# Four-layer transformer stack on one core: the slots of all stages placed anew

## The diff under test

All slots of all stages get new numbers in all six classes. The numbers of warm-up products, every operation, buffer and wait, and the rules in `stages_of` stay. Several entries are bounded below by those rules: a load of batch b >= 3 by its input buffer, `restack` by the split ahead of it, `values` by the end of the last half of its kind less 2. So -196.8 and -116.9 of `values_a` and -108.4 and -94.1 of `values_b` in the class None all come out as -38, where -35.3 and -34.6 stood. The class None in full, and of the others what moves the start and the end:

```diff
     None: {
-        "load": [-146.7],
-        "prepare_front": [-118, -106.5, -100.7, -95, -90.3],
-        "restack_a": [-93, -57.1],
-        "row_maxima0": [-64, -60, -55, -51, -48.2, -45, -43.2, -35.5, -35.2],
-        "max_rows0": [-26.7, -22.6],
-        "row_maxima1": [-33.3, -32.5, -25.8, -20.5, -15.7, -13.7, -9.2, -6, -6],
-        "max_rows1": [-1.7, 2.2],
-        "values_a": [-35.3, -35.2],
-        "half_norm": [29.9],
-        "middle_front": [37, 38.7, 45, 48, 57.5, 58.5, 62.3, 65, 70, 70.8],
-        "restack_b": [81.3, 92.5],
-        "middle_back": [74, 80, 85, 90, 90, 92.5, 94, 98, 106, 110, 113],
-        "values_b": [-34.6, -34.5],
-        "half_norm_b": [22.4],
-        "finish": [34.5, 35.2, 38.2, 40.5, 44.2, 48.7, 53.2, 53.7, 57, 57, 63.2, 71.5],
+        "load": [-338.5],
+        "prepare_front": [-128.9, -119, -95.6, -94.1, -89.2],
+        "restack_a": [-79.7, -64.3],
+        "row_maxima0": [-64.4, -61.5, -61.3, -54.4, -52.2, -48.9, -42.4, -37.7, -35.4],
+        "max_rows0": [-34.4, -13.1],
+        "row_maxima1": [-31.5, -27.5, -23.2, -22.6, -17.3, -14, -9.6, -5.6, -1],
+        "max_rows1": [0.3, 2],
+        "values_a": [-196.8, -116.9],
+        "half_norm": [34.4],
+        "middle_front": [36, 40.2, 48.3, 51.9, 55.3, 56.2, 64.6, 67.4, 70.2, 72.1],
+        "restack_b": [6.2, 33.6],
+        "middle_back": [73.7, 82.3, 88.5, 89.9, 90.3, 95.1, 96.5, 100.8, 102, 110.4, 113.2],
+        "values_b": [-108.4, -94.1],
+        "half_norm_b": [24.4],
+        "finish": [32.9, 34.7, 37, 37.5, 41.5, 46.4, 49.5, 52, 55.5, 58.5, 66.5, 120.9],
...
     0: {
-        "row_maxima0": [-71.4, -58.5, -49.5, -46.8, -44.9, -40.9, -38.9, -38.2, -38],
-        "row_maxima1": [-34.2, -32, -19.7, -16.5, -15.5, -9.9, -9.5, -7.5, -7.5],
-        "max_rows1": [-2, 6],
+        "row_maxima0": [-97.9, -95.9, -88.1, -78.5, -77.1, -73.7, -72.7, -68, -51.7],
+        "row_maxima1": [-39.8, -28, -22.1, -14.6, -14.3, -4.5, 0.9, 2.1, 3.3],
+        "max_rows1": [3.7, 6.1],
...
     1: {
-        "load": [-75.8],
-        "prepare_front": [-67.5, -55.7, -55.5, -49.3, -47.6],
-        "row_maxima0": [-29, -27.2, -26.5, -25.5, -25, -24.1, -20.8, -17.8, -17.3],
+        "load": [-93],
+        "prepare_front": [-80.3, -66.1, -59.7, -55.8, -51],
+        "row_maxima0": [-32.3, -30.9, -30.1, -29.3, -26.1, -25.9, -23.2, -21, -20.2],
...
     -2: {
-        "finish": [36, 36.3, 38, 47.7, 48, 49.5, 53.5, 57, 58.8, 61.8, 66.5, 66.7],
+        "finish": [32.6, 35.5, 37.5, 39.8, 43, 46.1, 48.9, 65.5, 65.9, 83.4, 87.9, 88.4],
...
     -1: {
-        "restack_b": [73.6, 123.7],
-        "middle_back": [72.6, 73.3, 76.3, 76.8, 80.3, 81.3, 81.5, 82.6, 83.3, 85.3, 85.3],
-        "finish": [38.4, 44, 44.5, 47, 49, 50.7, 58, 60.7, 62, 64, 64.3, 64.7],
+        "restack_b": [32.2, 149.4],
+        "middle_back": [59.1, 62.7, 71.1, 71.7, 74.1, 78.1, 81.7, 86.4, 86.9, 89, 89.3],
+        "finish": [43.6, 48.2, 80.2, 96.7, 100.9, 117, 122.6, 133.7, 146.8, 165.7, 178.9, 202.8],
```

More of the change, by code:

```diff
@@ L56 @@
         "warm": [0, 0, 0, 0, 1, 0, 1, 0, 1, 0, 0, 0, 0, 0, 3, 1, 1, 5, 1, 0, 0, 1],
-        "load": [-135],
-        "prepare_front": [-112.5, -107.8, -106, -106, -100.3],
-        "restack_a": [-51.1, -48],
-        "row_maxima0": [-71.4, -58.5, -49.5, -46.8, -44.9, -40.9, -38.9, -38.2, -38],
-        "max_rows0": [-23.8, -18.5],
-        "row_maxima1": [-34.2, -32, -19.7, -16.5, -15.5, -9.9, -9.5, -7.5, -7.5],
-        "max_rows1": [-2, 6],
[L64 to L71, removed]
+        "load": [-166.6],
+        "prepare_front": [-129, -124.2, -114.7, -112.1, -102.8],
+        "restack_a": [-82, -30.5],
+        "row_maxima0": [-97.9, -95.9, -88.1, -78.5, -77.1, -73.7, -72.7, -68, -51.7],
+        "max_rows0": [-40.5, -27.4],
+        "row_maxima1": [-39.8, -28, -22.1, -14.6, -14.3, -4.5, 0.9, 2.1, 3.3],
+        "max_rows1": [3.7, 6.1],
+        "values_a": [-92.7, -57.5],
+        "half_norm": [26.7],
+        "middle_front": [34.3, 35, 36.5, 41.1, 42.8, 45.4, 48.4, 49.5, 51.3, 52.4],
+        "restack_b": [83.6, 98.2],
+        "middle_back": [61.7, 62.7, 67, 71.4, 73.3, 73.8, 78.3, 82.5, 88, 90.9, 91.5],
+        "values_b": [-38.1, -18.3],
+        "half_norm_b": [25],
+        "finish": [40.9, 41.7, 44.9, 45.8, 47.9, 54.4, 55.1, 59.7, 65.2, 67.4, 89.9, 114.2],
     },
@@ L74 @@
         "warm": [0, 0, 0, 6, 0, 0, 0, 5, 0, 0, 0, 0, 2, 0, 0, 1, 1, 0, 6, 6, 0, 0],
-        "load": [-75.8],
-        "prepare_front": [-67.5, -55.7, -55.5, -49.3, -47.6],
-        "restack_a": [-39.3, -31.5],
-        "row_maxima0": [-29, -27.2, -26.5, -25.5, -25, -24.1, -20.8, -17.8, -17.3],
[L79 to L89, removed]
+        "load": [-93],
+        "prepare_front": [-80.3, -66.1, -59.7, -55.8, -51],
+        "restack_a": [-49.1, -43.6],
+        "row_maxima0": [-32.3, -30.9, -30.1, -29.3, -26.1, -25.9, -23.2, -21, -20.2],
+        "max_rows0": [-19.5, -15.2],
+        "row_maxima1": [-17.3, -15.9, -14.1, -13.7, -13.4, -9.8, -8.1, -7.3, -5.4],
+        "max_rows1": [-4.2, 0.3],
+        "values_a": [-33.4, -23.5],
+        "half_norm": [22.4],
+        "middle_front": [40.4, 48, 48.5, 52.7, 55.3, 59.7, 63.9, 66, 71.1, 71.8],
+        "restack_b": [117.6, 119.3],
+        "middle_back": [75.9, 82.5, 87.5, 91.6, 91.7, 102.4, 103.7, 110, 113.1, 121.4, 125.8],
+        "values_b": [-22, -21.7],
+        "half_norm_b": [25.1],
+        "finish": [32.6, 34.2, 36.6, 37.3, 40, 45.1, 45.6, 50, 55, 59.6, 71.9, 100.2],
     },
@@ L92 @@
         "warm": [0, 0, 0, 0, 0, 0, 0, 0, 4, 2, 0, 0, 1, 0, 0, 0, 0, 6, 0, 0, 0, 2],
[L93 to L107, removed]
+        "load": [-107.2],
+        "prepare_front": [-126, -86.8, -81.8, -74.1, -56.7],
+        "restack_a": [-48.8, -41.9],
+        "row_maxima0": [-37.6, -36.1, -32.6, -27.8, -22.9, -22.9, -22.1, -20.4, -19.5],
+        "max_rows0": [-17.7, -12.8],
+        "row_maxima1": [-19.2, -15.2, -14.1, -9.5, -8.5, -6.2, -3.9, -3.9, -1.1],
+        "max_rows1": [0.5, 3.9],
+        "values_a": [-191.4, -76.2],
+        "half_norm": [35.3],
+        "middle_front": [41.7, 42.5, 49.5, 55.5, 58.7, 61.7, 65.4, 66.1, 69.4, 73.2],
+        "restack_b": [125, 170.1],
+        "middle_back": [78, 82.6, 90.1, 98, 98.1, 99.8, 99.8, 104.4, 109.1, 112.9, 116.8],
+        "values_b": [-59.7, -48.4],
+        "half_norm_b": [23.1],
+        "finish": [42.5, 44.6, 47.2, 48.1, 53.4, 56.1, 58.1, 60.5, 65.9, 70.2, 71.4, 105.8],
     },
@@ L110 @@
         "warm": [0, 0, 0, 0, 0, 0, 0, 1, 3, 0, 0, 0, 0, 0, 2, 2, 0, 0, 0, 0, 0, 0],
[L111 to L124, removed]
-        "finish": [36, 36.3, 38, 47.7, 48, 49.5, 53.5, 57, 58.8, 61.8, 66.5, 66.7],
+        "load": [-136.9],
+        "prepare_front": [-155, -117.5, -96, -93.8, -89],
+        "restack_a": [-72.8, -46.9],
+        "row_maxima0": [-67, -64.7, -60.5, -59.1, -56.4, -54.3, -51.8, -51.8, -51.2],
+        "max_rows0": [-45.8, -24],
+        "row_maxima1": [-42.8, -41.2, -34.9, -32.4, -23, -19.4, -16.6, -10.7, -6.1],
+        "max_rows1": [-2, 8],
+        "values_a": [-205.1, -113.8],
+        "half_norm": [29.4],
+        "middle_front": [34.2, 36.2, 42, 47.8, 54.8, 59.5, 63.1, 66.3, 70, 72.9],
+        "restack_b": [105.7, 148.8],
+        "middle_back": [76.2, 83.1, 83.9, 88.1, 89.4, 90.6, 96.9, 98, 100.5, 101.4, 101.5],
+        "values_b": [-79.6, -18.7],
+        "half_norm_b": [31.4],
+        "finish": [32.6, 35.5, 37.5, 39.8, 43, 46.1, 48.9, 65.5, 65.9, 83.4, 87.9, 88.4],
     },
@@ L128 @@
         "warm": [0, 0, 0, 0, 0, 0, 0, 0, 1, 0, 0, 0, 4, 0, 5, 1, 0, 0, 10, 10, 1, 0],
[L129 to L138, removed]
-        "restack_b": [73.6, 123.7],
-        "middle_back": [72.6, 73.3, 76.3, 76.8, 80.3, 81.3, 81.5, 82.6, 83.3, 85.3, 85.3],
-        "values_b": [-47.9, -11.3],
-        "half_norm_b": [25.4],
-        "finish": [38.4, 44, 44.5, 47, 49, 50.7, 58, 60.7, 62, 64, 64.3, 64.7],
+        "load": [-114.6],
+        "prepare_front": [-120.9, -97.7, -95.9, -82.7, -79.3],
+        "restack_a": [-129.9, -114.9],
+        "row_maxima0": [-63.8, -60.7, -60.3, -57.2, -56.2, -54.3, -52.3, -46, -42.3],
+        "max_rows0": [-19.6, -10.7],
+        "row_maxima1": [-41.1, -36, -34.5, -32.4, -25.9, -17.1, -13.9, -6.9, -4.1],
+        "max_rows1": [-0.4, 2.3],
+        "values_a": [-66.8, -63.2],
+        "half_norm": [34.5],
+        "middle_front": [36.4, 42.9, 42.9, 45.1, 46.6, 51.6, 52.8, 54.8, 55.7, 57.9],
+        "restack_b": [32.2, 149.4],
+        "middle_back": [59.1, 62.7, 71.1, 71.7, 74.1, 78.1, 81.7, 86.4, 86.9, 89, 89.3],
+        "values_b": [-12.3, -8.4],
+        "half_norm_b": [19.2],
+        "finish": [43.6, 48.2, 80.2, 96.7, 100.9, 117, 122.6, 133.7, 146.8, 165.7, 178.9, 202.8],
     },
```

## What the kernel has to compute

```python
def attn_a(x):   # k_eff, v_eff: products of the weights alone
    c_kv = x @ W_dkv.T
    q = (x @ W_dq.T @ W_uq.T).reshape(B, T, 16, 8)
    q_lat = einsum('bqhd,hdl->bhql', q, k_eff)
    p = softmax(causal(einsum('bhql,bkl->bhqk', q_lat, c_kv) / sqrt(8)))
    y_lat = einsum('bhqk,bkl->bhql', p, c_kv)
    return einsum('bhql,hld->bqhd', y_lat, v_eff).reshape(B, T, C)

def ffn(x):      # x_prev: the token before
    xr, xk = (mu * x + (1 - mu) * x_prev for mu in (mu_r, mu_k))
    return sigmoid(xr @ W_r) * (square(relu(xk @ W_k)) @ W_v)

def attn_b(x):
    q, k, v = heads(x @ Wq), heads(x @ Wk), heads(x @ Wv)
    return merge(softmax(causal(8.0 * l2norm(q) @ l2norm(k).T)) @ v) @ Wo

x = x + attn_a(layernorm(x)); x = x + ffn(layernorm(x))
x = x + attn_b(layernorm(x)); x = x + ffn(layernorm(x))
```

## Where the time went without the edit

| what | value |
|---|---|
| median of three runs | 1028.55 us (1026.61 to 1030.89) |
| span of the profiled execution | 1027.0 us |
| TensorE busy | 927.4 us (90%) |
| VectorE busy | 848.6 us (83%) |
| ScalarE busy | 762.6 us (74%) |
| GpSimd busy | 279.0 us (27%) |
| the chain that ended last | PE 46%, DVE 29%, ACT 14%, issue 6% |

### Profiler output for the unedited kernel

One profiled execution on the slowest core, in us unless ns is written; L12 is line 12 of the kernel. 1 busy time (PEld: TensorE's weight loads), 2 busy tenths in 40 slices (PEclk: granted clock), 3 DMA queues, 4 the chain that ended last, 5 costly groups with the idle time before them and its releaser, 6 DMA issues.

```text
span 1027.0 us, 43853 instructions
## 1 busy us (share of the span) xinstructions
PE 927.4 (90%) x19167; PEld 520.2 (51%) x19167; DVE 848.6 (83%) x2117; ACT 762.6 (74%) x1042; POOL 279.0 (27%) x261
## 2 busy tenths in 40 slices
PE   3788889999999999999999999999989999999797
PEld 1434545555555555554555555454545445555455
DVE  3978978999798898989898988989898987965644
ACT  2166577778877788888878788887878778888782
POOL 6101223223133132323233232323232132223211
PEclk8689999999999999999999999999999999999999
DMA  5355333356426172734527181634627071505130
GB/s 140 70 122 114 91 110 95 90 141 165 109 89 181 41 202 46 190 74 127 146 74 194 43 204 44 185 79 107 167 81 191 23 208 35 134 6 135 44 95 22
DMA packets 94384, 113.37 MB, mean 110 GB/s; under 512 B 15216, under 2 KB 81904, under 8 KB 94192
## 3 DMA queue, kind: packets, MB, share of 16 engines
q1 hardware_dynamic: 94192, 110.56, 41.3%
HBM read 55.22 MB, written 54.53 MB: 107 GB/s over the span
## 4 chain that ended last, share of the span: by engine, by line
PE 46%; DVE 29%; ACT 14%; issue 6%; DMA 2%; SPq 1%; POOL 1%; DVEq 0%; POOLq 0%; ACTq 0%
PE acc L748 17%; DVE rowmax L1105 12%; PE pool L609 10%; PE pool L731 9%; ACT prob L954 7%; PE pool L660 3%; PE pool L624 3%; DVE ssum L1227 2%; PE pool L676 2%; ACT vals_a L940 1%; DVE stats L1051 1%; DVE xn L1063 1%; ACT vals_b L940 1%; DVE rest_q L1076 1%; DVE step_r L1247 1%
## 5 line engine op out<-in xcount | busy, mean ns | idle before, releaser
L954 ACT ACTIVATE prob<-pool 128x1024 f32<-128x1024 f32 x576 | 567.9, 1034 | 111.2 <-PE pool L676 107.9
L1105 DVE TENSOR_REDUCE rowmax<-pool 128x2 f32<-128x1024 f32 (+7 forms) x480 | 357.0, 792 | 40.5 <-PE pool L676 38.4
L748 PE MATMUL acc<-prob,vals_a 128*32 128x64 f32 (+7 forms) x2048 | 164.8, 415 | 0.0
L748 PE MATMUL acc<-prob,vals_b 128*32 128x512 f32 (+7 forms) x2048 | 161.1, 413 | 3.1 <-issue 1.7
L660 PE MATMUL pool<-stack_ka,stack_qa 48*64 48x512 bf16 (+7 forms) x2048 | 116.8, 296 | 36.7 <-DVE rowmax L1105 11.8
L676 PE MATMUL pool<-mask_t,ident_b 64*64 64x128 bf16 (+1 forms) x2304 | 129.8, 213 | 1.3 <-issue 1.2
L731 PE MATMUL pool<-stack_qa,stack_ka 51*64 51x512 bf16 (+7 forms) x2048 | 109.9, 293 | 17.3 <-DVE rowmax L1105 8.3
L731 PE MATMUL pool<-stack_qb,stack_kb 48*64 48x512 bf16 (+7 forms) x2048 | 108.6, 292 | 7.8 <-DVE rowmax L1105 4.8
L1344 POOL TENSOR_TENSOR rstd<-mv,minus_half 128x4 f32<-128x4 f32 x64 | 65.5, 1023 | 151.9 <-DVE mv L1058 151.9
L660 PEld LDWEIGHTS pool<-stack_ka,stack_qa 48*64 48x64 bf16 x2048 | 43.2, 107 | 98.6 <-issue 49.8
L1356 POOL TENSOR_TENSOR parts_q<-rest_q,parts_q 128x512 bf16<-128x512 f32 x32 | 37.1, 1159 | 185.3 <-DVE parts_q L1079 185.3
(11 more groups left out here) (135 smaller groups left out, 1394.4 us busy)
## 6 DMA issues: line engine op xcount, KB each, us to landing
stack_qa<-scratch_qa SPq DMA_DIRECT2D x64, 192.0 KB, 3.9
stack_ka<-scratch_ka SPq DMA_DIRECT2D x64, 192.0 KB, 4.2
stack_kb<-scratch_kb SPq DMA_DIRECT2D x64, 192.0 KB, 4.3
stack_qb<-scratch_qb SPq DMA_DIRECT2D x64, 192.0 KB, 5.1
scratch_qa<-parts_q SPq DMA_DIRECT2D x16, 384.0 KB, 5.5
scratch_ka<-parts_k SPq DMA_DIRECT2D x16, 384.0 KB, 4.3
scratch_qb<-parts_q SPq DMA_DIRECT2D x16, 384.0 KB, 2.6
scratch_kb<-parts_k SPq DMA_DIRECT2D x16, 384.0 KB, 2.7
```

The source lines that it names most:

```text
L748: last = eng.matmul(acc[32 * j:32 * j + 32, BLK * blk:T], vals[a][:, blk, GROUP * g + j, :], prob[n % NPROB][:, k, at:at + T - BLK * blk], ...
L954: eng.activation(prob[n % NPROB][:, :, :], place["unit", n][0][:, :, :], ACT.Exp, scale=scale).then_inc(S["exped"], 1)
L1105: last = eng.tensor_reduce(to, of, axis=AX.X, op=ALU.max)
```

## Timing with the edit

The edit saved 0.75% of the run time.

The changed kernel takes 1022.77 us (median of 20 runs, 1019.06 to 1030.29), the kernel before 1030.84 us (20 runs, 1026.14 to 1034.71). The ratio is 0.9925, with a 95% interval from 0.9912 to 0.9938: faster by 0.75%, or 8 us. The forecast was 1017 us.

A forecast was written before the change was run, and what follows sets the result against it. The prediction took TensorE to bound the kernel and summed start, middle and end as 1028.5 - 2.5 - 8 - 1 = 1017 us, range 1000 to 1038; faster 0.60, within half a per cent 0.16, slower 0.24.

The forecast's parts named there:

- remaining 99.6 us of idle time: TensorE's idle time: 15.1 us in the first 25 us, 12.5 to 77 us, 7.6 in the last 26, about 64 between.
- TensorE as the bound: Whole kernel: TensorE bounds it, busy for 927.4 us of a span of 1027.0, and that work stays.
- Start, 2.5 us off: Second batch's normalisation and projections pass about three first-batch row maxima, 792 ns each; its stacks arrive about 2.4 us sooner.
- Middle, an eighth of 64 us or 8 us off: Ordinary batches: respread maxima, feed-forward and normalisations change the PSUM banks' turns; an eighth of the thinly spread idle time goes.
- End, 1 us off: Last batch but one's gate and value products fill TensorE's final idle: 2.2 us gained, last residual sum waits perhaps 1 us.
- The way to slower, value copies ahead of the first exponentials: Ordinary batches: four ScalarE copies, 1.5 us, precede each half's first exponential; if half reaches TensorE, 1045 us; slower 0.24.

## Review

### Why the time came close and its three terms did not

The main cause of the measured 0.75% is a gain of which the larger part is lost again. The new places shorten TensorE's waits, which is worth some 23 us (1 - 0.9773 of 1030.84), and about 15 of these are given back, because in the ordinary batches two VectorE steps now fall into running GpSimd operations on SBUF and stand still until those end. Shown: with all slots of the change kept, and GpSimd alone made to wait for those two steps, the kernel took 1007.89 us (ratio to before 0.9773 [0.9744, 0.9802]), the changed kernel 1022.77 us (0.9925 [0.9912, 0.9938]).

Which waits went is read from the traces alone. In six and a half ordinary batches (from the end of batch 3's second attention to the end of batch 12's first) TensorE idled for 22.5 us before, 22.7 us after the change, and 12.1 us with GpSimd waiting. Waits that a row maximum or an exponential ended were 15.6 us before, 2.7 after the change and 1.4 with GpSimd waiting; waits for normalised inputs and split maxima, the results of the two lengthened steps, were none before, 12.7 us after the change, and 1.2 with GpSimd waiting. Which slots shorten the former was not isolated.

- **"The change alters no operation, so that work stays, and only the remaining 99.6 us of idle time can shrink or grow."** For TensorE this nearly held (927.4 and 930.1 us busy), but the prediction let no other engine's work grow either, and this failed: VectorE's busy time grew by 35 us on the same 2117 instructions (848.6 to 883.9). The duration of an instruction is no constant of the program: a step in the splitting of the row maxima (L1120) takes 185 ns, and up to 1272 ns in ten of its 32 executions after the change. Moving slots moves what runs beside what.
- **TensorE as the bound.** Half right. It is busy for 90%, but VectorE has as little room in an ordinary batch: in the first attention of batch 10 of the changed kernel VectorE idled for 1.2 us of 29.7, TensorE for 1.1. The chain that ended last went through VectorE for 46% after, before for 29%. Time lost on VectorE was felt: 19 us less of it, with GpSimd waiting (883.9 to 864.8), went with 15 us less for the kernel.
- **Start, 2.5 us off.** The direction held in the traces, the size did not: 8 us by the end of the fifth first-layer attention. The term was worked out from three row maxima of the first batch, which the second batch's projections now pass. The first attention came out 2.1 us later, and the four first-layer ones behind it 3 to 4 us shorter each (39.0 to 34.9 us for the second batch's), with VectorE idle for 1.5 us in place of 4.5 in that one; the second attention of batch 1, among them, took 2.9 us more. By which slots was not isolated.
- **Middle, an eighth of 64 us or 8 us off.** This term came out with the other sign: between the ends of the first attentions of batches 4 and 14 the changed kernel lost 8 us (583.1 to 591.2 us). The gain was there, and hidden: the same part took 579.1 us with the two steps moved out of GpSimd's way (1008.85 us), and 574.8 with GpSimd waiting. So by these traces the new places brought 4 to 8 us here, and 12 to 16 were lost. Not all of that loss need be the overlaps: in the traced execution of the changed kernel two of these halves, with a stop of TensorE each that is told below, took some 3.5 us more than their neighbours.
- **End, 1 us off.** The named part missed. The gate and value products of the last batch but one do run behind the last attention, and the last residual sum waits for them as forecast. But the last attention, out of which they were to take 2.2 us, took 23.2 us, where it took 22.8 (TensorE was busy in it for 21.1 us in place of 21.6, at a granted clock of 0.93 in place of 1.00), and from its end to the end of the kernel it is now 21.1 us (1021.9 - 1000.8), where it was 19.2. Gains that were not forecast outweigh it: the second attention of batch 14 takes 29.7 us, where it took 34.2; two TensorE waits in it, 3.3 us for the scaled queries and keys and 1.6 us for the mixed input, are nearly gone. That of batch 12 takes 24.4 us, where it took 28.8. With the last two batches' tables alone in the kernel before, batch 12's again took 24.4 us, but batch 14's 34.1 and the kernel 1044.92, so that part of the gain hangs on the slots before it.
- **The way to slower, value copies ahead of the first exponentials.** It did not come. ScalarE waits longer ahead of the second attention's copies (6.9 us before, 23.9 after, over all 64), but its exponentials wait less for scores (107.9 to 77.1 us). What cost time was the meeting of VectorE and GpSimd, and the prediction had no term for it.

The last residual sum, in the timeline of the kernel after:

```profile
1002.47 0.71 DVE L1274 STREAM_TRANSPOSE yT<-y_b 128x512 f32<-128x512 f32 x1
1003.11 0.65 DVE L1202 SCALAR_TENSOR_TENSOR ffn_prod<-ffn_gate,pool 128x512 f32<-128x512 f32 x1
1005.21 0.69 DVE L1279 TENSOR_TENSOR x_b<-pool,x_ffn 128x512 f32<-128x512 f32 x1 [1.45 <-POOL x_out L1421]
...
1003.90 1.27 POOL L1421 TENSOR_TENSOR x_out<-x_b,ffn_prod 128x512 f32<-128x512 f32 x1 [2.54 <-DVE ffn_prod L1202]
```

From `yT` to `x_b` are 2.7 us; before it was 2.1 (1009.50 to 1011.56). The rest of the 1.9 us comes behind it.

The forecast of 1017 us, 11.5 us under the time it started from, was therefore near the measured 8 us by luck: start and end gained more than their terms, and the middle lost what it was to gain.

### What to carry to other kernels

A VectorE instruction on SBUF operands that stands right behind the producer of a GpSimd operation can meet that operation. Look for groups whose mean rises between two profiles though their shape and count stay; then move that step ahead of the producer, or let GpSimd wait. Here some twenty such meetings of two steps cost 15 us of 1023. Do not count a moved instruction at its old duration, and do not count on the gain of a part of a fitted schedule: two mixtures of the old and the new tables, at 1051.78 and 1044.92 us, were each slower than both kernels.

### What the runs showed that was not expected

The cost is one-sided. GpSimd's residual sum behind the feed-forward takes 1.27 us as a mean before and 1.29 after, while the VectorE instruction that meets it goes from 0.19 to 1.26; in all ten of these meetings VectorE started later. Not every overlap costs: after the change, 35 instructions of the last feed-forward's layer norm (`xn` from `x_b`) start inside a GpSimd operation on 128x4 elements (`rstd`), and take 337 to 346 ns, as elsewhere.

TensorE also stops at times for nothing that the profile shows. In the kernel after, around 543 us (columns as in the windows above):

```profile
540.00:542.00 2.00, 1.83 (x48) 0.89 (x40) 2.00 (x4) 1.97 (x4) 0.51 (x1) 1.00 1.05 219
542.00:544.00 2.00, 0.32 (x1) 0.10 (x2) 1.31 (x2) 0.96 (x1) 0.00 (x0) 1.00 1.07 370
546.00:548.00 2.00, 2.00 (x20) 0.87 (x16) 0.00 (x0) 0.60 (x1) 0.39 (x1) 0.50 0.53 142
```

It idled for 1.65 us with all DMA engines busy (share 1.07), the granted clock was then 0.50 (1.2 in place of 2.4 GHz), and the half (the second attention of batch 6) took 31.1 us, where the same half a batch earlier took 27.6. A like stop of 2.1 us stands at 721 us, with the same fall of the clock behind it, in a half of 31.0 us. Shorter ones stand in the kernel before (1.03 us at 666 us) and in the one in which GpSimd waits (1.21 us at 704 us), also at a DMA share of 1.00 and 1.08, without a fall of the clock. What makes them, and how much of the time they cost from run to run, stays open.
